# Relative attention on one core: queries loaded once per unit, keys in one load, four of 32 moves on another queue

**Trace summary.** The page is one execution under the profiler, slowest core; times in us unless marked ns, Lnnn a source line. Parts: engine busy times, 40 slices in busy tenths (PEclk is TensorE's granted clock), DMA queues, the critical chain, the costliest instruction groups (busy, mean ns, idle before and its releaser), DMA issues. The chain is left out here.

```text
span 3814.3 us, 78416 instructions
## 1 busy us (share of the span) xinstructions
PE 3116.4 (82%) x22900; PEld 2541.1 (67%) x22900; DVE 2742.1 (72%) x8031; ACT 2240.0 (59%) x3242; POOL 2092.3 (55%) x2926
## 2 busy tenths in 40 slices
PE   7996779948999254988989889888898887479994
PEld 6883368846888132767777777777677776467883
DVE  7887978867777472777777677677677776477774
ACT  3433334425777123777777777777787775156773
POOL 2222111157466315767777777777777764475664
PEclk9996689958999685999999999999999999679997
DMA  9102000012477685778888878887788875213776
GB/s 383 83 0 102 0 12 0 0 44 70 145 247 235 186 276 152 192 188 199 199 198 202 195 190 202 191 193 187 190 204 199 195 191 131 100 45 101 246 245 223
DMA packets 574892, 604.65 MB, mean 159 GB/s; under 512 B 379361, under 2 KB 422385, under 8 KB 571058
## 3 DMA queue, kind: packets, MB, share of 16 engines
q0 software_dynamic: 313088, 307.66, 31.8%
q1 hardware_dynamic: 261426, 292.45, 25.6%
HBM read 186.82 MB, written 124.78 MB: 82 GB/s over the span
## 5 line engine op out<-in xcount | busy, mean ns | idle before, releaser
L1988 POOL DMA_DIRECT2D rel_score<-rel_padded x1376 | 845.0, 623 | 343.7 <-PE rel_o L2045 158.7
L2094 ACT COPY rel_padded<-rel_u 128x1024 f32<-128x1024 f32 x512 | 518.8, 1013 | 353.1 <-PE rel_u L2006 342.2
L2006 PE MATMUL rel_u<-rel_pos,rel_u_queries 128*128 128x512 f32 x1024 | 464.0, 476 | 198.3 <-ACT rel_padded L2094 125.1
L2152 DVE CUSTOM_DVE_ANT_0 rel_score<-rel_s,rel_score 128x512 f32<-128x512 f32 x688 | 470.4, 685 | 164.7 <-PE rel_s L2020 106.5
L2158 DVE COPY rel_score<-rel_tps 128x512 f32<-128x512 f32 x602 | 414.4, 689 | 207.9 <-PE rel_tps L2030 206.7
L2020 PE MATMUL rel_s<-rel_keys,rel_s_queries 128*128 128x512 f32 x1024 | 510.2, 519 | 52.9 <-DMA rel_s_queries<-q_scratch 24.1
L2100 ACT ACTIVATE rel_score<-rel_score,rel_neg_max 128x512 f32<-128x512 f32 x688 | 498.6, 725 | 85.3 <-DVE rel_neg_max L2152 59.1
L2006 PEld LDWEIGHTS rel_u<-rel_pos,rel_u_queries 128*128 128x128 f32 x1024 | 326.2, 332 | 271.1 <-ACT rel_padded L2094 178.8
L1988 POOL DMA_DIRECT2D all_x<-rel_padded x672 | 412.6, 623 | 151.9 <-PE rel_o L2045 72.1
L2020 PEld LDWEIGHTS rel_s<-rel_keys,rel_s_queries 128*128 128x128 f32 x1024 | 319.5, 323 | 150.2 <-DVE rel_neg_max L2152 95.6
L2030 PE MATMUL rel_tps<-all_ident,rel_score 128*128 128x128 f32 x2752 | 379.0, 283 | 7.4 <-ACT rel_score L2100 5.5
(11 more groups left out here) (365 smaller groups left out, 6656.5 us busy)
## 6 DMA issues: line engine op xcount, KB each, us to landing
rel_score<-rel_padded POOLq DMA_DIRECT2D x1376, 128.0 KB, 4.7
all_x<-rel_padded POOLq DMA_DIRECT2D x672, 128.0 KB, 4.7
moe1a_w<-w_rows_scratch SPq DMA_DIRECT2D x78, 512.0 KB, 4.7
moe1b_w<-w_rows_scratch SPq DMA_DIRECT2D x78, 512.0 KB
expert_rows_scratch<-moe0a_zeros SPq DMA_DIRECT2D x24, 1397.5 KB, 35.8
rel_padded<-rel_padded SPq DMA_DIRECT2D x64, 224.0 KB, 6.3
q_scratch<-qkv_q_parts SPq DMA_DIRECT2D x48, 256.0 KB, 2.9
k_scratch<-qkv_k_parts SPq DMA_DIRECT2D x48, 256.0 KB, 3.4
```

What stands on the lines that cost most here:

```text
L1988: pool.dma_start(run_of(b.buffer(g), piece), shifted_run_of(g % 2, piece))\
L2006: last = pe.matmul(u_ps[:, c * S:(c + 1) * S], u_queries[z // 4][:, row::RUN // 2], pos[:, g, :], start=True, stop=True)
L2094: act.copy(padded[g % 2][:, 2 * z:2 * z + 2, 1:PAD_W], u_ps[:].rearrange("p (r e) -> p r e", r=2)).then_inc(u_copied, 1)
L2152: dve.tensor_tensor_reduce(rows, s_ps[c][:], rows, 1.0, 3.0e38, ALU.add, ALU.min, accum_out=neg_max[:, s % 4 * 2 + c:s % 4 * 2 + c + 1])\
```

**Timings so far.**

| | before |
|---|---|
| time, median of 3 | 3804.97 us (3802.04 to 3813.12) |
| profiled execution's own time | 3816.07 us, span 3814.3 us |
| PE / DVE / ACT / POOL busy | 82% / 72% / 59% / 55% |
| granted TensorE clock, mean | 0.892 |
| GpSimd's DMA queue (pieces and scatters), share of 16 engines | 31.8% |
| SyncE's DMA queue, share of 16 engines | 25.6% |
| first and last piece moved, start | 1472.1 and 3195.9 us |

**Task.**

```python
def _relative_shift(x):
    b, h, s, _ = x.shape
    x = jnp.pad(x, ((0, 0), (0, 0), (0, 0), (1, 0)))
    x = x.reshape(b, h, s + 1, s)
    return x[:, :, 1:, :].reshape(b, h, s, s)
...
q = heads(x @ Wq + bq)
k = heads(x @ Wk + bk)
val = heads(x @ Wv + bv)
pos = _sinusoid_pos_emb(S, D) @ Wp + bp
content_score = jnp.einsum('bhsp,bhtp->bhst', q + u, k)
pos_score = _relative_shift(jnp.einsum('bhsp,htp->bhst', q + v, pos))
score = (content_score + pos_score) / jnp.sqrt(jnp.float32(P))
weights = jax.nn.softmax(score, axis=-1)
out = jnp.einsum('bhst,bhtp->bhsp', weights, val)
return out.transpose(0, 2, 1, 3).reshape(B, S, D) @ Wo + bo
```

**Patch.** Queries go into three buffers (one for each unit in flight), are loaded once, and are read by both the position and the content matmuls. Keys are laid out in DRAM with 32 rows a head, the spare 8 of them zeroed by 16 new stores in the phase before, so that one transfer loads a group's keys. Four of a unit's 32 pieces are issued by SyncE after its loads, 28 by GpSimd. The position matmuls of a unit are spread a little earlier over the steps, and the projection waits for each quarter of its loads separately. Loop counters are rewritten as rounds of three batches.

```diff
@@ the phase before attention
+                for b in range(B):
+                    sp.dma_start(spare_key_rows(scratch["k"], b), zeros[:]).then_inc(stored, 16)
...
-                            sp.dma_start(parts_out(scratch["k"], b, slot), k_parts[par][:, part, :].bitcast(F32))\
+                            sp.dma_start(parts_out(scratch["k"], b, slot, SLOT), k_parts[par][:, part, :].bitcast(F32))\
...
+def spare_key_rows(dram, b):
+    return bass.AP(tensor=dram.tensor, offset=b * (HEADS * SLOT * S) + PARTS * S,
+                   ap=[[SLOT * S, HEADS], [S, SLOT - PARTS], [1, S]])
+def group_keys(dram, b, g):
+    return bass.AP(tensor=dram.tensor, offset=b * (HEADS * SLOT * S) + g * (P * S), ap=[[S, P], [1, S]])
@@ attention
-    AHEAD = [(0,), (1, 2), (3,), (4,), (5,), (6, 7), (), ()]
+    AHEAD = [(0, 1), (2,), (3,), (4,), (5, 6), (7,), (), ()]
+    SP_PIECES, POOL_PIECES = PIECES[:4], PIECES[4:]
...
-        u_queries = [ph.sb(f"u_queries{k}", [P, RUN // 2 * P], F32R) for k in range(2)]
-        s_queries = [ph.sb(f"s_queries{k}", [P, RUN // 2 * P], F32R) for k in range(2)]
+        queries = [[ph.sb(f"queries{i}_{k}", [P, RUN // 2 * P], F32R) for k in range(2)] for i in range(TURNS)]
...
                 def load_keys(b, g):
-                    for h in range(GROUP):
-                        sp.dma_start(keys[g % 2][h * SLOT:h * SLOT + PARTS, :].bitcast(F32),
-                                     head_keys(scratch["k"], b.n, g * GROUP + h)).then_inc(keys_loaded[g % 2], 16)
+                    sp.dma_start(keys[g % 2][:].bitcast(F32), group_keys(scratch["k"], b.n, g))\
+                        .then_inc(keys_loaded[g % 2], 16)
...
+                def move_pieces(b, g):
+                    wait_for_run(sp, b, g)
+                    for piece in SP_PIECES:
+                        sp.dma_start(run_of(b.buffer(g), piece), shifted_run_of(g % 2, piece))\
+                            .then_inc(sp_pieces_moved[g % 2], 16)
...
                 def unit(b, g):
-                    if unit_after(b, g, 2):
-                        wait_apart(sp, u_ready, UNIT * (N + 2), passed)
-                        load_queries(u_queries, u_queries_loaded, *unit_after(b, g, 2), 1)
                     if not first:
                         wait_apart(sp, s_ready, RUN * N, passed)
-                    load_queries(s_queries, s_queries_loaded, b, g, 1)
+                    if unit_after(b, g, 2):
+                        load_queries(*unit_after(b, g, 2), 1)
+                        move_behind(*unit_after(b, g, 2))
                     if unit_after(b, g, 1):
                         load_keys(*unit_after(b, g, 1))
-                    if unit_after(b, g, 2):
-                        move_behind(*unit_after(b, g, 2))
-                    if unit_after(b, g, 1):
                         if not first:
                             wait_apart(sp, pv_ready, TILES * N, passed)
                         load_values(*unit_after(b, g, 1))
                     if unit_after(b, g, 2):
                         move_wrapped(*unit_after(b, g, 2))
-                    if unit_after(b, g, 1):
+                    if unit_after(b, g, 3):
                         wait_apart(sp, s_ready, RUN * N + RUN // 2, passed)
-                        load_queries(s_queries, s_queries_loaded, *unit_after(b, g, 1), 0)
-                    if unit_after(b, g, 3):
-                        wait_apart(sp, u_ready, UNIT * (N + 2) + UNIT // 2, passed)
-                        load_queries(u_queries, u_queries_loaded, *unit_after(b, g, 3), 0)
+                        load_queries(*unit_after(b, g, 3), 0)
+                    if unit_after(b, g, 2):
+                        move_pieces(*unit_after(b, g, 2))
...
@@ projection
+        x_loaded = [ph.sem(f"x_loaded{k}") for k in range(4)]
+        o_loaded = [ph.sem(f"o_loaded{k}") for k in range(4)]
...
                 def transpose(b, par):
+                    if b % 4 == 0:
+                        pe.wait_ge(o_loaded[b // 4], 16)
...
-                pool.wait_ge(x_loaded, 16 * 4)
-                with pool.Fori(0, B) as b:
+                for k in range(4):
+                    pool.wait_ge(x_loaded[k], 16)
+                    with pool.Fori(4 * k, 4 * k + 4) as b:
```

More of the change, by code:

```diff
@@ L1530, in qkv_phase @@
         bias_parts = ph.sb("bias_parts", [HEADS, 2, S], F32R)
-        zeros = ph.sb("zeros", [HEADS * (SLOT - PARTS - 2), S])
+        zeros = ph.sb("zeros", [HEADS * (SLOT - PARTS), S])
         q_ps = [ph.ps(f"qps{i}", [P, S]) for i in range(2)]
@@ L1577, in _ @@
                         .then_inc(stored, 16)
-                sp.dma_start(pos_out(scratch, PARTS + 2, SLOT - PARTS - 2), zeros[:]).then_inc(stored, 16)
+                sp.dma_start(pos_out(scratch, PARTS + 2, SLOT - PARTS - 2), zeros[0:HEADS * (SLOT - PARTS - 2), :])\
+                    .then_inc(stored, 16)
+                for b in range(B):
+                    sp.dma_start(spare_key_rows(scratch["k"], b), zeros[:]).then_inc(stored, 16)
                 with sp.Fori(0, B // 2) as i:
@@ L1584, in _ @@
                         for slot, part in ((0, 0), (1, 1), (2, 0)):
-                            sp.dma_start(parts_out(scratch["q"], b, slot), q_parts[par][:, part, :].bitcast(F32))\
+                            sp.dma_start(parts_out(scratch["q"], b, slot, PARTS), q_parts[par][:, part, :].bitcast(F32))\
                                 .then_inc(stored_qk[par], 16)
                         for slot, part in ((0, 0), (1, 0), (2, 1)):
-                            sp.dma_start(parts_out(scratch["k"], b, slot), k_parts[par][:, part, :].bitcast(F32))\
+                            sp.dma_start(parts_out(scratch["k"], b, slot, SLOT), k_parts[par][:, part, :].bitcast(F32))\
                                 .then_inc(stored_qk[par], 16)
@@ L1591, in _ @@
                             .then_inc(stored_qk[par], 16)
-                sp.wait_ge(stored, 16 * (B + 6))
+                sp.wait_ge(stored, 16 * (2 * B + 6))
                 for par in range(2):
@@ L1711, in pos_rows, with parts_out @@
     return bass.AP(tensor=scratch["pos"].tensor, offset=0, ap=[[S, P], [P * S, HEAD_GROUPS], [1, S]])
[L1714 to L1722, removed]
+def parts_out(dram, b, slot, rows):
+    return bass.AP(tensor=dram.tensor, offset=b * (HEADS * rows * S) + slot * (HD * S),
+                   ap=[[rows * S, HEADS], [S, HD], [1, S]])
+def spare_key_rows(dram, b):
[3 more added lines that the diff above has]
+    return bass.AP(tensor=dram.tensor, offset=b * (HEADS * SLOT * S) + g * (P * S), ap=[[S, P], [1, S]])
 def head_queries(dram, b, h, half):
@@ L1754, in relative_attention_phase, with n @@
     TURNS = 3
-    AHEAD = [(0,), (1, 2), (3,), (4,), (5,), (6, 7), (), ()]
+    AHEAD = [(0, 1), (2,), (3,), (4,), (5, 6), (7,), (), ()]
     PIECES = [(2 * far + near) * EIGHT + 4 * half + i for i in range(4) for near in range(2) for far in range(2)
               for half in range(2)]
+    SP_PIECES, POOL_PIECES = PIECES[:4], PIECES[4:]
     BEHIND_MOVES = 16 * 2
-    QUERY_LOADS = KEY_LOADS = 16 * GROUP
+    QUERY_LOADS = 16 * GROUP
     @dataclass(frozen=True)
     class Batch:
-        n: object
+        round: object
         turn: int
+        @property
+        def n(self):
+            return self.round * TURNS + self.turn
         def moved(self, by):
-            return Batch(self.n + by, (self.turn + by) % TURNS)
+            return Batch(self.round + (self.turn + by) // TURNS, (self.turn + by) % TURNS)
         def unit(self, g):
@@ L1773, in buffer, with buffer_uses @@
             return (self.turn * HEAD_GROUPS + g) % TURNS
+        def buffer_uses(self, g):
+            return self.round * HEAD_GROUPS + (self.turn * HEAD_GROUPS + g) // TURNS
         def known(self):
-            return isinstance(self.n, int)
+            return isinstance(self.round, int)
     def batch(n):
-        return Batch(n, n % TURNS)
+        return Batch(n // TURNS, n % TURNS)
     def over_turns(eng, body):
@@ L1785, in over_turns @@
             for k in range(TURNS):
-                body(Batch(i * TURNS + (1 + k), (1 + k) % TURNS))
+                body(Batch(i + (1 + k) // TURNS, (1 + k) % TURNS))
         for n in range(B - TURNS, B):
@@ L1816, in relative_attention_phase @@
         back_ps = ph.ps("back", [P, S])
-        u_queries = [ph.sb(f"u_queries{k}", [P, RUN // 2 * P], F32R) for k in range(2)]
-        s_queries = [ph.sb(f"s_queries{k}", [P, RUN // 2 * P], F32R) for k in range(2)]
+        queries = [[ph.sb(f"queries{i}_{k}", [P, RUN // 2 * P], F32R) for k in range(2)] for i in range(TURNS)]
+        all_queries = [half for unit_queries in queries for half in unit_queries]
         keys = [ph.sb(f"keys{i}", [P, S], F32R) for i in range(2)]
@@ L1835, in relative_attention_phase @@
         pos_loaded = ph.sem("pos_loaded")
-        u_queries_loaded = [ph.sem(f"u_queries_loaded{k}") for k in range(2)]
-        s_queries_loaded = [ph.sem(f"s_queries_loaded{k}") for k in range(2)]
```

(62 more changed lines are left out.)

5 lines of the change are left out of this document (2 added, 3 removed).

**Predicted.** The prediction took PE, coupled step by step with ACT and DVE, to bound attention. Queries -50, projection -16 and zero stores +5 summed to -61 us, giving 3744 us, range 3695 to 3782 us.

**Outcome.** Run time went up by 6.9%.

The changed kernel takes 4077.02 us (4061.01 to 4082.26) against 3809.05 us for the kernel before, run beside it: 1.069 times as long (95% interval 1.064 to 1.074). It is 268 us slower, where 3744 us was forecast.

What follows compares the result with a forecast made beforehand.

Steps and rivals of the forecast that it cites:

- What bounds attention, and GpSimd's slack: Attention: PE with ACT and DVE is the bound; GpSimd's moves have slack, so 28 instead of 32 shorten nothing by themselves.
- Queries loaded once, 50 us off: Attention: PE waits 0.9 us a unit for late queries, 57 us over 64 units; nearly all goes, counted as 50 us.
- its wait for ACT's copy: Attention: PE's wait for ACT's copy out of the single position buffer, 24.3 us, stays and takes a little back.
- Projection by quarters, 16 us off: Output projection: with a semaphore for each quarter of the loads, 12 of 16 batches hide under them, saving 16 us.
- 16 stores of zeros, 5 us on: Ahead of the stores of queries and keys: 4.2 MB of zeros, 18 us of transfer, mostly hidden, adding 5 us.
- the sentence on the other side: Attention: SyncE's wait and shared queue make keys or queries late, 1.5 us a unit, about 3845 us; slower 0.04.

**Why the prediction was wrong.**

**The main cause.** The loss comes from the four shift moves of a unit that SyncE issues just ahead of the second half of the queries. Their 512 KB stand in front of the loads on SyncE's queue; in 36 waits of the changed kernel's trace PE wanted these loads 12.0 us after their issue, in the median, and could use them only after 15.3 us. With all 32 moves on GpSimd and the rest of the change kept the kernel took 3750 us, against 4077 for the whole change and 3809 for the kernel before. So the four moves cost 327 us, 5.1 us for each of the 64 units, and all other parts together gain 58 us.

**What the 5.1 us are made of.** The 5.1 us are the mean over the whole program; from 1520 to 3100 us alone a unit takes 31.6 us in the changed kernel and 26.3 with all moves on GpSimd, 5.3 us less. PE is idle 3.7 us longer in it, and its waits for queries are 3.6 us. The other 1.6 us are PE's busy time for the same work, 26.1 us in place of 24.5 us, at a mean granted clock of 0.92 in place of 0.99. After one wait of 6.04 us for queries the granted clock was 0.50 and eight transposes took 1.91 us in place of 1.04. The rows go together, but no run holds the clock, so that the late queries cause this part too is argued and not shown.

**What bounds attention, and GpSimd's slack: right.** The prediction said that PE with ACT and DVE sets the pace and that 28 moves on GpSimd in place of 32 shorten nothing. With 32 on GpSimd and every wait of PE for queries gone after the start, no kernel of those run was clearly faster, and PE is busy 93% of 1520 to 3100 us. No run takes four moves off GpSimd without issuing them elsewhere, so the second half of the statement was not tested by itself.

**Queries loaded once, 50 us off: the number about right, in part by luck, and hidden.** With all moves on GpSimd, attention from its first to its last copy took 1659.1 us against 1718.9 before, 59.8 us less. This includes the single key load and the new spread of the position matmuls, which were not run apart. From 1520 to 3090 us PE's waits for queries of 36.0 and 20.6 us are gone, as forecast. But its wait for ACT's copy, which the prediction said would stay and take a little back, fell from 99.8 to 28.6 us; its wait for DVE's maximum rose from 10.1 to 54.3 us; and the granted clock rose from 0.95 to 0.99. How much of the gain is the queries' is not shown. In the change as made nothing of the gain is seen, since the same loads became late for another reason.

**Projection by quarters, 16 us off: right.** DVE's idle time before its 16 adds fell from 43.3 to 27.2 us:

```profile
L2281 DVE TENSOR_TENSOR all_x<-proj_y,proj_x_saved 128x512 f32 (+1 forms) x16 | 11.1, 691 | 27.2 <-POOL proj_x_saved L2271 27.2
```

**16 stores of zeros, 5 us on: right in size.** Attention's first copy starts 5.5 us later (1459.2 against 1453.7 us). In the runs made from the changed kernel with all these stores kept it starts 4 to 11 us later (1457.9 to 1464.3 us). The loads at attention's start changed too, so the stores' own part is not shown.

**The step that failed: no term for the four moves on SyncE's queue.** The sum was -50 - 16 + 5, as if a transfer that leaves GpSimd were gone. They appeared only in the sentence on the other side, at 1.5 us a unit and 3845 us in all, for two reasons: SyncE would stand until the unit's copies are done, and the moves share its queue with the loads. The second was the mechanism, at less than half its size: PE waits 3.6 us a unit for queries, and the unit grows by 5.1. The first, SyncE's wait, is free: with SyncE waiting at that place and moving nothing the kernel took 3750.6 us, against 3750.3 without the wait. What costs is the transfers in front of the loads. With the four moves issued some 10 us later, behind the second half of the queries and the keys, the kernel took 3839 us: their place is worth 238 of the 327 us. The remaining 89 us go with waits that this trace still shows from 1520 to 3090 us: PE 78.0 us for queries, and GpSimd 506.7 us for the wrapped row (the part of the padded buffer's last row that is moved last). With no moves on SyncE these are 0 and 6.7 us.

**How the size could have been had.** In the kernel before, GpSimd's queue, which carries only the shift moves (pieces) in this stretch, takes 64.3% of 16 DMA engines from 2100 to 2500 us (packets, MB, share):

```profile
q0 software_dynamic: 67749, 62.08, 64.3%
```

That is for 472 pieces in 400 us, so a piece is 8.7 us of one engine's time and four pieces 35 us (estimates). Over 16 engines that is 2.2 us; over four it is 8.7 us. Each piece has 4 partitions, and in the changed kernel 3.4 to 3.9 of their packets are in flight at a time. The Trainium skill, DMA: Bandwidth & Descriptors, section Why a DMA increments its semaphore by 16 and not by 1, says that the slowest dimension's size sets how many engines share a transfer (4 for a piece). The trace agrees with the four in flight; it does not name the engines. A hold of some nine microseconds in front of loads that PE waits for was the risk to write down beforehand, and it can be had from the page before and the shape of one transfer. That the loads are wanted twelve microseconds after their issue was read only from the kernel after.

**Why it is a threshold.** With two moves on SyncE the kernel took 3761 us, 11 above none; with four, 4077. PE wants the second half of the queries about 12 us after its loads are issued. In the packet records its last packet ends, in the median, 7.3 us after the issue with no moves ahead, 8.5 us with two and 14.5 us with four. So up to the slack of the loads a hold is nearly free here, and beyond it every unit pays. The second half is not all of it: 130 us of the loss went when the position matmuls did not need it (a run that read other rows' queries for them), and the waits then moved to the wrapped row, the first half and the keys.

**What stays open.** Idle copies of the same bytes from DRAM to DRAM at the same place cost 66 us in the shape of 4 groups and 45 us as 64 rows, so the shape by itself moved only 20 us. (Measured against the kernel before that ran beside each, they are 65 and 39 us.) With them the last packet of the second half of the queries ends 9.7 and 8.7 us after the issue, mostly inside the slack (PE waits 36.1 and 27.6 us for queries from 1520 to 3090 us, against 180.7 with the real moves), and GpSimd waits 271 and 183 us for the wrapped row in the same stretch, so part of their cost lies there. That real moves inside SBUF hold the queue longer (about 9.2 against 6.4 us in 4 groups, estimated from packet times) and cross the threshold fits the 14.5 us and the runs with two and four moves. Why their packets take longer is not known. A real move spread over 16 partitions was not tried, so how much of the 327 us the shape of the moves makes is not shown.

**What to carry to other kernels.**

A transfer moved to another queue is not removed: write down what stands behind it there, how long after its issue that is wanted, and how long the moved transfer holds the queue, by engine time over the engines that its shape uses. Here a handover that fitted into the slack cost almost nothing and one a few microseconds longer cost in every round, so try one and two moves before four, and put bulk transfers behind urgent loads. Count more than the wait itself when PE is the one that waits: here 3.6 us of waits came with units 5.1 us longer. When a change has several parts, run each alone: here one part of 327 us hid others worth 58.

**What the runs showed of the hardware.**

- Two moves of 128 KB ahead of the loads cost 11 us over 64 units, four cost 327 us.
- Issuing four loads of 24 KB took 7.07 us behind four pieces, and 3.74 us without pieces on that queue, at the same distance from GpSimd's own pieces.
- Here a small transfer took on the delay of what was ahead of it: values (72 KB) landed in 12.1 us directly behind the pieces, while keys (256 KB) ahead of them landed in 7.4 us.
- GpSimd's pieces suffer as well: the median landing time of those into `rel_score` went from 4.7 to 6.8 us, and of those into `all_x` from 4.9 to 6.9, although the DMA engines' share fell from 0.82 to 0.69.
- Four moves inside SBUF put the last packet of the query loads behind them 7.2 us later (14.5 against 7.3 us after the issue), four copies of the same bytes from DRAM to DRAM in 4 groups 2.4 us later (9.7 us).
- After PE had waited 6.04 us the granted clock was 0.50, and eight transposes took 1.91 us in place of 1.04. After a wait of 2.29 us it was 1.00. Over steady attention it was 0.95 before, 0.92 after and 0.99 with all moves on GpSimd.
